# Block 0's recurrence placed ahead of the router's rows in a recurrent and mixture-of-experts kernel

**Trace summary.** The page is one execution under the profiler, slowest core; times in us unless marked ns, Lnnn a source line. Parts: engine busy times, 40 slices in busy tenths (PEclk is TensorE's granted clock), DMA queues, the critical chain, the costliest instruction groups (busy, mean ns, idle before and its releaser), DMA issues.

```text
span 374.3 us, 7588 instructions
## 1 busy us (share of the span) xinstructions
PE 344.4 (92%) x2246; PEld 314.4 (84%) x2247; DVE 242.9 (65%) x596; ACT 226.9 (61%) x493; POOL 172.0 (46%) x175
## 2 busy tenths in 40 slices
PE   1898666999999999998999999999999999999894
PEld 1787544888888888887999999999999999988784
DVE  4954969769787887869455454545455455348576
ACT  2797382596867678594555555555555555575761
POOL 6000002878888887850244444444444444552350
PEclk9859695999999999999999999999999999999998
DMA  8999900141413811112022222222222222139993
GB/s 210 315 242 196 174 11 10 36 121 37 127 39 112 272 43 43 36 51 49 21 59 72 63 67 57 71 57 71 57 70 57 58 70 57 38 53 214 180 131 114
DMA packets 43059, 35.14 MB, mean 94 GB/s; under 512 B 5424, under 2 KB 39008, under 8 KB 43024
## 3 DMA queue, kind: packets, MB, share of 16 engines
q1 hardware_dynamic: 34416, 20.22, 24.0%
q0 software_dynamic: 7808, 14.17, 15.5%
q10 hardware_dynamic: 816, 0.52, 0.5%
HBM read 19.16 MB, written 16.78 MB: 96 GB/s over the span
## 4 chain that ended last, share of the span: by engine, by line
PE 72%; DVE 10%; DMA 6%; ACT 6%; issue 4%; SPq 0%; POOL 0%; ACTq 0%; DVEq 0%; POOLq 0%
PE pair L811 13%; PE pair L545 7%; PE pair L802 6%; PE pair L794 6%; PE pair L547 6%; PE pair L796 6%; PE pair L795 6%; PE pair L546 6%; DMA results<-moved 4%; PE bytok L678 4%; PE bytok L644 3%; PE turned L776 2%; PE pair L589 2%; PE bytok L618 2%; DMA room<-in_L_attn_x_dram 2%
## 5 line engine op out<-in xcount | busy, mean ns | idle before, releaser
L480 POOL DMA_INDIRECT slots<-xn,slot_i x64 | 81.7, 1277 | 74.6 <-DVE slot_i L1372 55.4
L503 POOL DMA_INDIRECT moved<-state,room x71 | 68.2, 960 | 97.0 <-DVE state L1589 97.0
L1581 DVE TENSOR_TENSOR act_e<-rec_room,pair 128x352 f32<-128x352 f32 x71 | 37.0, 521 | 45.1 <-ACT rec_room L1075 45.1
L811 PE MATMUL pair<-wd_sb,rec_room 128*128 x426 | 59.0, 274 | 0.7 <-ACT rec_room L1079 0.7
L1079 ACT ACTIVATE rec_room<-pair 128x384 f32<-128x384 f32 x71 | 34.9, 492 | 37.7 <-PE pair L802 37.7
L811 PEld LDWEIGHTS pair<-wd_sb,rec_room 128*128 128x128 f32 x426 | 56.4, 191 | 0.9 <-issue 0.9
L1075 ACT ACTIVATE rec_room<-pair 128x352 f32<-128x352 f32 x71 | 32.9, 464 | 32.0 <-PE pair L796 30.3
L794 PE MATMUL pair<-up_hi,part_hi 128*128 x142 | 52.0, 366 | 0.0
L796 PE MATMUL pair<-up_hi,part_lo 128*128 x142 | 45.8, 323 | 0.0
L795 PE MATMUL pair<-up_lo,part_hi 128*128 x142 | 45.6, 321 | 0.0
L971 ACT ACTIVATE act_room<-pair 128x512 f32<-128x512 f32 (+1 forms) x48 | 28.7, 597 | 22.5 <-PE pair L547 21.5
(11 more groups left out here) (182 smaller groups left out, 722.1 us busy)
## 6 DMA issues: line engine op xcount, KB each, us to landing
room<-slots SPq DMA_DIRECT2D x71, 65.0 KB, 1.8
slots<-results SPq DMA_DIRECT2D x10, 455.0 KB, 10.9
results<-moved POOLq DMA_DIRECT2D x6, 512.0 KB, 8.4
room<-in_L_attn_x_dram SPq DMA_DIRECT2D x8, 256.0 KB, 4.6
results<-in_L_ffn_Wg_dram SPq DMA_DIRECT2D x8, 176.0 KB, 3.1
results<-in_L_ffn_Wu_dram SPq DMA_DIRECT2D x8, 176.0 KB, 3.6
moved<-state,room POOLq DMA_INDIRECT x71
wd_sb<-in_L_ffn_Wd_dram SPq DMA_DIRECT2D x2, 512.0 KB, 6.4
```

What stands on the lines that cost most here:

```text
L480: pool.indirect_dma_start(slots, bass.IndirectOffsetOnAxis(ap=slot_i[:, c, t : t + 1], axis=0), xn[:, t, 0:ROW], None).then_inc(scattered[ ...
L503: pool.indirect_dma_start(moved, bass.IndirectOffsetOnAxis(ap=x_tile[:, t % RING, P : P + 1].bitcast(I32), axis=0), y_tile[:, t % 4, :], N ...
L811: last = pe.matmul(pair[2][:, 1, 0:P], actT[:, j % 2, c * P : (c + 1) * P], wd_flat[:, bass.ds(e * (EC * P) + c * P, P)], start=(c == 0), ...
L1581: dve.tensor_tensor(act_e[:, j % 2, 0:I], silu_e[:, j % 2, :], pair[j % 2][:, 1, 0:I], ALU.mult).then_inc(e_act_done, 1)
```

**Old kernel.**

| | before |
|---|---|
| time, median of 3 | 375.08 us (375.05 to 378.15) |
| profiled execution | 376.06 us, span 374.3 us |
| TensorE busy | 344.4 us, 92% of the span |
| VectorE busy | 242.9 us, 65% |
| ScalarE busy | 226.9 us, 61% |
| GpSimd busy | 172.0 us, 46% |
| mean granted TensorE clock | 0.955 of full speed |
| chain that ended last | TensorE 72%, VectorE 10%, DMA 6%, ScalarE 6%, issue 4% |

**Computes.**

```python
xn = _layernorm(x)
# branch s: a gated linear recurrence and an MLP of 512
h = _rmsnorm(xn, ln1_w)
x_in = h @ w_in.T
gate = sigmoid(h @ w_gate.T)
a = sigmoid(a_param + x_in @ w_a.T)
y = gate * _hawk_scan(x_in, a)      # new = a*state + sqrt(1 - a*a + 1e-8)*x_in
m = xn + y @ w_out.T
h2 = _rmsnorm(m, ln2_w)
s = m + silu(h2 @ w_mlp_gate.T) * (h2 @ w_mlp_up.T) @ w_mlp_down.T
# branch ffn: 8 experts of width 352, the best 2 for each token, and a shared expert of 176
logits = xn @ gate_w
top_v, top_i = top_k(logits, 2)
top_p = softmax(top_v)
expert_out = sum over the 2 of top_p * (silu(xn @ Wg[e]) * (xn @ Wu[e])) @ Wd[e]
shared = silu(xn @ Sg) * (xn @ Su) @ Sd
out = x + s * silu(expert_out + shared)
```

**Change tried.**

- The raw w_out and w_mlp_down are loaded into another buffer (act_room instead of rec_room).
- TensorE's front: block 0's decay, input and gate products come first; the gate is written to the bank that held the decay (pair[0]) in place of pair[2]. The router's turns and logits of the eight blocks are spread behind, among the turned weights, block 0's projection and block 1's first products. The matmuls that rank the tokens move behind block 0's MLP products.
- ScalarE's and VectorE's fronts are reordered to match.
- VectorE's routing was interleaved with block 0; it is now interleaved with blocks 0 and 1, written out, and VectorE's loop over blocks starts at 2.
- The two shares of a token, before 1/(1+e) and e/(1+e) with e = exp(gap), are now 0.5 - 0.5 t and 0.5 + 0.5 t with t = tanh(gap/2); they are computed later on ScalarE, behind block 0.
- Of the last stage, one silu of the final sum moves from within block 6 to ahead of block 7.

The diff, cut to its core:

```diff
-        raw_out = carve(rec_room, rec_raw, [P, REC])
-        raw_down = carve(rec_room, rec_raw, [P, INTER])
+        rec_raw[0] = 2 * RC * BLK
+        raw_out = carve(act_room, act_raw, [P, REC])
+        raw_down = carve(act_room, act_raw, [P, INTER])
...
-            pool.wait_ge(weights_ready, 1)
+            pool.wait_ge(weights_ready, 2)
...
-            router_banks = (bytok, pair[2][:, 0, :])
+            router_banks = [(bytok, pair[2][:, 0, :])[b % 2 or b > 4] for b in range(NB)]
+            router_free = (0, 0, 1, 2, 3, 4, 6, 7)
...
+                if isinstance(b, int) and b == 0:
+                    pe.wait_ge(router_xT_taken, 5)
+                else:
                     pe.wait_ge(shared_done, b)
...
+                pe.wait_ge(ranks_taken, 1) if not isinstance(b, int) else None
...
-                pe.wait_ge(hT_lo_done, 2)
+                pe.wait_ge(hT_lo_done, 3)
...
+            turn_h(0)
+            pe.wait_ge(w_lo_done, 2)
+            pe.wait_ge(hT_lo_done, 1)
+            rec_pair(0)
+            rec_pair(1)
             turn_x(0)
-            turn_h(0)
             turn_x(1)
-            for b in range(NB):
-                logits(b)
-                if b + 2 < NB:
-                    turn_x(b + 2)
-                if b == 2:
-                    pe.wait_ge(w_lo_done, 2)
-                    pe.wait_ge(hT_lo_done, 1)
-                    rec_pair(0)
-                if b == 3:
-                    rec_pair(1)
-                if b == 5:
-                    pe.wait_ge(out_loaded, 32)
-                    pe.wait_ge(t_decay_done, 1)
-                    turn_weights(banks[0], columns(raw_out, RC)).then_inc(wT_done, 1)
-                    turn_weights(banks[1], columns(raw_down, IC)).then_inc(wT_done, 1)
-            pe.wait_ge(router_xT_taken, NB)
-            rec_chunk(2, 0)
-            pe.wait_ge(logits_taken, 1)
-            rec_chunk(2, 1).then_inc(pair_done, 1)
+            pe.wait_ge(t_decay_done, 1)
+            rec_chunk(2, 0, 0)
+            rec_chunk(2, 1, 0).then_inc(pair_done, 1)
             turn_h(1)
+            logits(0)
+            turn_x(2)
+            pe.wait_ge(out_loaded, 32)
+            pe.wait_ge(t_gate_done, 1)
+            turn_weights(banks[0], columns(raw_out, RC)).then_inc(wT_done, 1)
+            turn_weights(banks[1], columns(raw_down, IC)).then_inc(wT_done, 1)
+            logits(1)
+            turn_x(3)
             pe.wait_ge(mlp_loaded, 32)
             pe.wait_ge(feed_done, 1)
             turn_weights(banks[2], [raw_mlp[:, c, :] for c in range(IC)]).then_inc(wT_done, 1)
             turn_weights(banks[3], [raw_mlp[:, IC + c, :] for c in range(IC)]).then_inc(wT_done, 1)
-            pe.wait_ge(wT_taken, 1)
-            run_block(0, before=0)
+            logits(2)
+            turn_x(4)
+            pe.wait_ge(wT_taken, 2)
+            pe.wait_ge(hT_lo_done, 2)
+            rec_pair(0)
+            logits(3)
+            turn_x(5)
+            logits(4)
+            project(0)
+            pe.wait_ge(w_lo_done, 4)
+            rec_pair(1)
+            turn_x(6)
+            logits(5)
+            turn_x(7)
+            logits(6)
+            logits(7)
+            rec_chunk(2, 0)
+            pe.wait_ge(logits_taken, 1)
+            rec_chunk(2, 1).then_inc(pair_done, 1)
+            pe.wait_ge(sh_lo_done, 1)
+            shared_up(0, 2, 0)
+            turn_h2(0)
+            shared_up(0, 2, 1)
+            mlp_up(0, 2)
+            rank_tokens()
...
             take(wa_t[:, :, :], turned[:, :]).then_inc(waT_taken, 1)
-            take_x(0)
-            h_hi(0)
-            normalise(2)
-            take_x(1)
-            normalise(3)
-            root_of_variance(2)
-            take_x(2)
-            normalise(4)
-            take_x(3)
-            root_of_variance(3)
-            normalise(5)
-            take_x(4)
-            root_of_mean_square(1)
-            normalise(7)
...
-                if ahead:
+                if ahead and not first:
                     rec_decay(b + 1, q)
-                if ahead:
                     rec_square(b + 1)
-                if first:
-                    experts_gap()
                 mid_root(b)
                 if ahead:
                     rec_root(b + 1)
-                if not first:
-                    silu_table()
-                    if not ahead:
-                        silu_final(2)
-                    take_h2_hi(b)
-                    if ahead:
-                        rec_gate(q)
+                silu_table()
+                if not ahead:
+                    silu_final(2)
+                take_h2_hi(b)
+                if ahead:
+                    rec_gate(q)
...
-                    if ahead == 1 and n == SC + IC - 1:
-                        silu_final(0)
...
+            h_hi(0)
+            root_of_variance(1)
+            silu_table()
+            normalise(2)
             act.wait_ge(ap_half_done, 1)
             rec_decay(0, 0)
             rec_square(0)
+            take_x(0)
+            rec_gate(0, 0)
+            h_hi(1)
+            take_x(1)
+            root_of_variance(2)
+            root_of_variance(3)
+            rec_root(0)
+            root_of_mean_square(1)
+            act.wait_ge(wT_done, 4)
+            take(wout_t[:, :, :], pair[0][:, 0, 0:REC], 0.5).then_inc(wT_taken, 1)
+            take(wdown_t[:, :, :], pair[0][:, 1, :]).then_inc(wT_taken, 1)
+            normalise(3)
+            take_x(2)
+            normalise(5)
+            root_of_mean_square(2)
+            root_of_mean_square(3)
+            act.wait_ge(shared_loaded, 16 * 6)
+            act.activation(sh_hi[:, :], raw_shared[:, :], ACT.Copy).then_inc(sh_hi_done, 1)
+            act.wait_ge(wT_done, 6)
+            weight_hi(2, pair[1][:, 0, :], ln2)
+            weight_hi(3, pair[1][:, 1, :], ln2)
+            take_x(3)
+            block_x_hi(0)
+            take_x(4)
+            silu_table()
+            rec_decay(1, 3)
+            act.wait_ge(scan_done, RC)
+            rec_square(1)
             take_x(5)
             take_x(6)
             take_x(7)
-            act.wait_ge(shared_loaded, 16 * 6)
-            act.activation(sh_hi[:, :], raw_shared[:, :], ACT.Copy).then_inc(sh_hi_done, 1)
-            block_x_hi(0)
-            rec_root(0)
-            root_of_mean_square(2)
-            root_of_mean_square(3)
-            act.wait_ge(wT_done, 4)
-            take(wout_t[:, :, :], pair[0][:, 0, 0:REC], 0.5).then_inc(wT_taken, 1)
-            rec_gate(0)
-            h_hi(1)
-            take(wdown_t[:, :, :], pair[0][:, 1, :]).then_inc(wT_taken, 1)
-            act.wait_ge(wT_done, 6)
-            weight_hi(2, pair[1][:, 0, :], ln2)
-            weight_hi(3, pair[1][:, 1, :], ln2)
 
             def experts_gap():
                 act.wait_ge(gap_done, 1)
-                act.activation(egap[:, :], gap[:, :], ACT.Exp).then_inc(egap_done, 1)
+                act.activation(egap[:, :], gap[:, :], ACT.Tanh, scale=0.5).then_inc(egap_done, 1)
 
             run_block(0, first=1, split=1)
+            experts_gap()
...
+            silu_final(0)
...
-            def share_sum():
+            def first_share():
                 dve.wait_ge(egap_done, 1)
-                routed(dve.tensor_scalar(esum[:, :], egap[:, :], 1.0, None, ALU.add))
-
-            def first_share():
-                follow()
-                routed(dve.reciprocal(weight, esum[:, :]))
+                dve.tensor_scalar(weight, egap[:, :], -0.5, 0.5, ALU.mult, ALU.add).then_inc(weights_ready, 1)
 
             def second_share():
-                follow()
-                dve.tensor_tensor(p2[:, :], egap[:, :], weight, ALU.mult).then_inc(weights_ready, 1)
+                dve.wait_ge(egap_done, 1)
+                dve.tensor_scalar(p2[:, :], egap[:, :], 0.5, 0.5, ALU.mult, ALU.add).then_inc(weights_ready, 1)
...
-            statistics(1)
             scales(0)
             normalise(0)
             h_scales(0)
             dve.wait_ge(r1_done, 1)
             make_h(0)
-            scales(1)
-            normalise(1)
+            statistics(1)
             weight_lo(0, pair[0][:, 0, :], ln1)
-            statistics(2)
             h_lo(0)
-            scales(2)
-            statistics(3)
-            scales(3)
-            normalise(6)
+            scales(1)
             dve.wait_ge(small_loaded, 16 * (3 + RC))
             dve.tensor_scalar(ap_half[:, :], ap_sb[:, :], 0.5, None, ALU.mult).then_inc(ap_half_done, 1)
-            h_scales(1)
+            normalise(1)
+            dve.wait_ge(xn_done[1], 1)
             make_h(1)
+            statistics(2)
             make_decay(0)
+            statistics(3)
             make_rest(0)
+            scales(2)
+            scales(3)
+            h_lo(1)
+            make_feed(0)
+            scan(0)
+            dve.wait_ge(consts_ready, 6)
+            make_y(0)
+            normalise(4)
+            weight_lo(2, pair[1][:, 0, :], ln2)
```

(180 more changed lines are left out.)

**After the run.** Change in run time: +1.6%.

The changed kernel took 382.85 us (median of 12, 380.38 to 387.08) beside 375.69 us for the kernel before: a ratio of 1.0164, with a 95% interval of 1.0136 to 1.0191, so 6 to 7 us slower. Ratios here are of mean times, and the changed kernel's two slowest executions, 386.26 and 387.08 us, are left out of this one as slow ones. The profiled execution of the changed kernel was one of its longer ones, 386.02 us with a span of 384.3 us; beside the profiled one before, 376.06 us, it is 10.0 us longer, so sums over the traces come out some 3 us above the difference of the medians, 7.2 us.

What follows compares the result with a forecast made beforehand. The prediction took the serial scatters, started by a late slot_i, to set the end: 17 us later, less 7 slack, some 10 us wait, less about 2 given back, 8 us slower. It forecast 383 us, range 374.5 to 389.

Steps and rivals of the forecast that it cites:

- Where slot_i comes to lie: VectorE's new order makes slot_i after block 2's feed, some 11 us after block 1's projection, at about 79 us instead of 62.
- The slack: Between the end of GpSimd's scatters and the first expert turn, slot_i could come only some 7 us later at no cost.
- The sum: At the experts: slot_i 17 us later, less 7 slack, makes TensorE wait some 10; less about 2 given back, 8 us slower.
- What the end of the scatters gives back: GpSimd's last scatters, without VectorE beside them at 0.96 us and 0.31 of idle each, give back about 2 us.
- The front: Ahead of the experts: block 0's y about 6 us earlier, block 1's y hardly gaining, its projection at about 68 us against 72.58.
- case of a front that closes its gaps: Front at full clock: block 1's projection at 54 us, slot_i at 65, end near 371; over 1% faster given chance 0.13.
- cold TensorE as a second cause: Experiments' rival: the front itself lost, by VectorE's routing among block 1 and a colder TensorE; no chance given.

**Why the prediction was right, and which of its sums were off.**

The prediction said 383 us, slower, because slot_i, the table of rows from which GpSimd's scatters start, would come too late for them. That mechanism held. **The main cause of the loss is that VectorE makes slot_i at 78.2 us instead of 62.1, behind block 2's feed, and that the 64 serial scatters that start from it end at 182.95 us, so that TensorE's first expert turn waits 14.4 us for its tile.** With the scatters of the second choice left out, so that nothing waits for them, the changed kernel took 366.1 us instead of 382.85; the kernel before took 376.2 without them and 376.6 with them. With the old order and only the scatters held back by 22.6 us, the kernel took 391.0 us. With slot_i made first in the changed kernel, it took 374.7 us.

- *Where slot_i comes to lie.* Predicted at 79 us, some 11 us behind block 1's projection at 68; measured at 78.2, 11.9 us behind a projection at 66.3. The order of VectorE's program and the step times of a block before were enough for this, though the two misses, 1.7 us too late and 0.9 too short, partly cancel, and the front's speed varies from one execution to another (below).
- *The slack.* The prediction let slot_i come 7 us later at no cost: before, the loads began at 166.84 us, landed 1.8 us later, and the turn was at 175.46. With the old order and the scatters started 22.6 us late, the turn came 14.0 us later; the difference of 8.6 is that slack and the scatters' 101.0 us in place of 102.9.
- *The sum.* The scatters start 16.6 us later; less the slack that leaves the turn some 10 us late, and 10.8 was measured. The prediction called this the wait. The wait is longer, 14.4 us, because TensorE itself was ready 3.6 us ahead of the old time of the turn: what the front gained was spent waiting. That the 8 us forecast lie so near the 7.2 between the medians is in part luck. The traced executions differ by 10.0 us, 10.8 up to the turn and 0.8 less behind it; the shorter executions of the changed kernel, which bring its median down, were not traced.
- *What the end of the scatters gives back.* The prediction took 2 us off, because VectorE would no longer work beside the last scatters; this term failed. The last nine did take 11.1 us in place of 12.3, at 0.96 us and 0.30 of idle each, but the first nine, with VectorE's long operations beside them, took 19.2 in place of 16.3. In total the scatters took 103.9 us, 1 more than before.
- *The front.* Block 0's y was put 6 us earlier; it ended 10.1 us earlier (41.6 to 31.6 us). Block 1's y, which the prediction said would hardly gain, ended 3.1 us earlier (69.4 to 66.2), and its projection came 6.3 us earlier, as TensorE before had come to it only 3.2 us behind that y. The change was thus worth more than thought: with nothing waiting for scatters it gains 10.1 us (376.2 to 366.1), where the prediction's case of a front that closes its gaps ended at 371 us.
- *What was left of the front's gain.* Of the 6.3 us, 2.7 went before the experts, most of it in block 1: with the routing among it on VectorE, it took 22.8 us from its projection to block 2's, against 20.55.
- *The end.* From ScalarE's squares in block 6 to the end the trace shows 42.8 us after and 44.1 before. Before, ScalarE waited 1.3 us there for loaded results, ahead of the silu of the final sum that the change moves from block 6 to ahead of block 7. The other traces fit: 42.7 us in both with the new order, and 44.3 and 46.4, with waits of 1.8 and 2.7, in the two with the old one. No run moved this silu alone, nor the tanh form of the shares, so what each is worth is argued only.

On the cold TensorE as a second cause: behind the wait the matmuls of the first tile took 0.49 us against 0.32, and the granted clock of the 10 us from the turn was 0.75 against 1.00 before. The squares of block 6 came 155.3 us behind the turn after and 154.8 before, so behind the turn the changed kernel lost about half a microsecond up to there.

**What to carry to other kernels.**

Work off the busy engine's path can still set the end: before reordering, measure from each result that starts a long serial chain (here slot_i and its 103 us of scatters) how much later it may come, and give that result an early place in the new order. Here the first place gave back 8.1 us of the 16.8 that the late scatters cost; it also held block 1 up by 6.0. An engine that gets faster meets such a chain sooner, and the gain turns into a wait: 3.6 of the 14.4 us here. To see what a reorder is worth, shorten the chain in both kernels; the difference that is left is the reorder's own.

**What the runs showed of the hardware that was not expected.**

In the changed kernel's trace, scatters beside VectorE's scan took over three times as long. From its timeline, a scatter beside the scan, and a later one that is undisturbed:

```profile
83.70 3.38 POOL L480 DMA_INDIRECT slots<-xn,slot_i  x1 [0.30 <-issue]
83.85 2.45 DVE L1214 TENSOR_TENSOR_SCAN state<-decay,carry,rec_room 128x512 f32<-128x512 f32 x2
...
90.05 0.97 POOL L480 DMA_INDIRECT slots<-xn,slot_i  x1 [0.30 <-issue]
```

The scatter took 3.38 us and ended 0.8 us behind the scan; undisturbed it takes 0.97. The scatter beside the next block's scan, at 104.62 us, took 3.51. The Trainium skill, "SBUF — State Buffer", section "SBUF: two separate sides", says that GpSimd cannot write the descriptors of its DMAs while VectorE, in certain operations, holds the port pair that the two share. The overlap in this trace fits that, but no run here took the scan away, so this cause is not shown.

The clock of the front makes one program run at different speeds. The changed kernel and the one with slot_i made first on VectorE have the same orders on all engines up to block 1's y, and in both TensorE idles 4.2 us at about 24 to 28 us, behind which the clock is at its lower level. Busy time in the stretches of 5 us from 35 to 45 us, with PEclk third from the right, after:

```profile
35.00:40.00 5.00, 5.00 (x24) 4.71 (x22) 3.40 (x8) 3.85 (x6) 0.00 (x0) 0.50 1.26 183
40.00:45.00 5.00, 5.00 (x23) 4.74 (x23) 0.94 (x4) 0.00 (x0) 0.00 (x0) 0.55 1.26 190
```

and with slot_i first:

```profile
35.00:40.00 5.00, 5.00 (x38) 4.68 (x37) 3.96 (x10) 4.34 (x6) 0.00 (x0) 0.88 1.23 206
40.00:45.00 5.00, 5.00 (x41) 4.65 (x39) 0.94 (x4) 1.75 (x7) 0.00 (x0) 1.00 1.23 198
```

TensorE is busy without a gap in both, but in the second the full clock comes back about 8 us earlier, 79 matmuls are done instead of 47, and block 1's projection comes at 62.63 instead of 66.30 us. The Trainium skill, "TensorE: Matmul & The Clock Gate", section "What's actually happening", says that the number of matmuls at the lower clock differs between runs of one kernel; these two traces, of kernels that are alike up to there, agree. It is a likely part of the spread of the changed kernel's times: its four executions below 381 us had a mean granted clock of 0.965 to 0.973, the traced one of 386.02 us had 0.949. Only that one was traced, so this is not shown.
